# Rounding the second expert matrices from DRAM straight into their DRAM copy, without bounce buffers

### What is the reference?

```python
def _L0_attn_ref(hs, ...):           # hs [8, 2048, 1024], one batch element per core
    q, k, v = (silu(causal_dwconv(hs @ W.T, w)) for W, w in ...)   # 4 heads of 256
    beta, gamma, mix = sigmoid(hs @ Wb.T), sigmoid(hs @ Wdec.T), sigmoid(hs @ Wmix.T + mix_bias)
    o_d = delta_rule_chunkwise(l2norm(q), l2norm(k), v, beta)      # state of 256x256 per head
    o = (1.0 - mix) * o_d + mix * ema(v, gamma)
    return (rms_norm(o) * onorm_w) @ Wo.T

def _L0_ffn_ref(x, choice_w, w1, w2):     # w1 [8, 1024, 2048], w2 [8, 2048, 1024]
    probs = softmax(einsum('bsd,ed->bse', x, choice_w))
    G, I = top_k(swapaxes(probs, -1, -2), 512)       # 512 tokens for each expert
    x_in = take(x, I)
    h = silu(einsum('bekd,edf->bekf', x_in, w1))
    x_mlp = einsum('bekf,efd->bekd', h, w2)
    return zeros_like(x).at[b_idx, I].add(G[..., None] * x_mlp)

x = layernorm(x + _L0_attn_ref(x, ...))
x = layernorm(x + _L0_ffn_ref(x, ...))
```

### What was edited?

GpSimd's queue rounds each quarter of a second matrix from `w2` in DRAM straight into `w216` in DRAM: 28 transfers of 1 MB written, two per unit, in place of 56 of 512 KB, four per unit. The bounce buffers, SyncE's 56 stores and the semaphores for them go; GpSimd no longer waits before a rounding. SyncE waits for all 28 at one place, before its loads of the copy. With the 8 KB (per partition) of bounce buffers gone, the tiles allocated after them lie elsewhere in the arena.

```diff
-NPC = 56
+NPC = 28
...
-    g.d["bnc"] = [ar.alloc(f"bnc{i}", 2048, U) for i in range(2)]
...
 def sp_out(g, Y):
     Y.wait_ge(g.pe_V.sem, g.pe_V.at(NU - 1, 1))
-    for i in range(2):
-        Y.wait_ge(g.d_bs[i].sem, g.d_bs[i].at(NPC - 2 + i))
...
 def sp_moe(g, Y):
-    for i in range(2):
-        Y.wait_ge(g.d_bs[i].sem, g.d_bs[i].at(NPC - 2 + i))
...
     for x in (6, 7):
         sp_stage(g, Y, x)
+    Y.wait_ge(g.d_cast.sem, g.d_cast.at(NPC - 1))
     for Q in range(4, 4 * E):
         load_w2(g, Y, Q)
...
-def chunk_of(w, x):
-
-    j = x % 8
-    return w[1 + x // 8][j // 2][:, 2048 * (j % 2):2048 * (j % 2 + 1)]
-
-
 def pool_cast(g, P, x):
-    if x >= 2:
-        P.wait_ge(g.d_bs[x % 2].sem, g.d_bs[x % 2].at(x - 2))
-    P.dma_start(out=g.bnc[x % 2], in_=chunk_of(g.w2, x)).then_inc(g.d_bl[x % 2].sem, g.d_bl[x % 2].up(x))
+
+    e, q = divmod(x + 4, 4)
+    P.dma_start(out=g.w216[e][q], in_=g.w2[e][q]).then_inc(g.d_cast.sem, g.d_cast.up(x))
...
             n, k = x[1:]
-            if k % 2 == 1 and 4 * n < NPC:
-                pool_cast(g, P, 4 * n + k // 2)
+            if k in (1, 5) and 2 * n < NPC:
+                pool_cast(g, P, 2 * n + k // 4)
...
 def sp_program(g, Y):
-    for x in range(NPC):
-        Y.wait_ge(g.d_bl[x % 2].sem, g.d_bl[x % 2].at(x))
-        Y.dma_start(out=chunk_of(g.w216, x), in_=g.bnc[x % 2]).then_inc(g.d_bs[x % 2].sem, g.d_bs[x % 2].up(x))
     sp_out(g, Y)
     sp_moe(g, Y)
     sp_final(g, Y)
```

More of the change, by code:

```diff
@@ L83 @@
     ("pe_o", 1), ("v_o", 1), ("a_sum", 1), ("p_rms", 1), ("pe_ot", 1), ("a_ot", 1), ("p_wo", 1),
-    ("pe_wo", 1), ("v_res", 1), ("v_bn", 1), ("v_mv", 1), ("p_ln", 1), ("d_out", 16), ("d_op", 16), ("v_il", 1), ("d_gy", 16), ("d_fo", 16), ("v_rs", 1),
+    ("pe_wo", 1), ("v_res", 1), ("v_bn", 1), ("v_mv", 1), ("p_ln", 1), ("d_out", 16), ("d_op", 16), ("v_il", 1), ("d_cast", 16), ("d_gy", 16), ("d_fo", 16), ("v_rs", 1),
     ("a_x1b", 1), ("a_x1f", 1), ("pe_xp", 1), ("a_xf", 1), ("pe_lg", 1), ("v_lg", 1), ("a_exp", 1), ("v_r2", 1),
@@ L88 @@
 ]
-SLOTS = [("d_hs", 4), ("d_w", 6), ("d_bl", 2), ("d_bs", 2), ("d_res", 6), ("d_x1b", 4), ("d_x1f", 6), ("d_w1", 6),
+SLOTS = [("d_hs", 4), ("d_w", 6), ("d_res", 6), ("d_x1b", 4), ("d_x1f", 6), ("d_w1", 6),
          ("d_ga", 4), ("d_w2", 6), ("d_e0", 3), ("d_sc", 4), ("d_fl", 8)]
```

### Where does the old version spend its time?

How to read it: one execution, slowest core, us unless ns; L and a number is a source line. 1 busy time by engine, 2 the same in 40 slices (tenths; PEclk the granted TensorE clock), 3 DMA queues, 4 the chain that set the end, 5 groups by cost and what they waited for, 6 DMA issues and landing times.

```text
span 1126.6 us, 20991 instructions; the slowest of 8 cores (1103.9 to 1126.6 us)
## 1 busy us (share of the span) xinstructions
PE 976.1 (87%) x6351; PEld 524.2 (47%) x6471; DVE 503.8 (45%) x1186; ACT 529.0 (47%) x877; POOL 314.7 (28%) x419
## 2 busy tenths in 40 slices
PE   3988979899989999989702899999999999999981
PEld 1455545556555656545402344444444444444430
DVE  3456656667666667776657222120202020202362
ACT  2566657666656766778844312222221212131351
POOL 1123334444544432222101232031303021231134
PEclk9999999999999999999955899999999999999996
DMA  9986988976887775336785999999898989893894
GB/s 249 170 158 138 158 179 168 180 178 151 155 183 168 156 160 138 123 124 235 250 291 216 276 163 208 218 213 213 172 227 159 231 153 240 145 296 94 291 347 163
DMA packets 48602, 217.95 MB, mean 193 GB/s; under 512 B 6133, under 2 KB 6133, under 8 KB 39152
## 3 DMA queue, kind: packets, MB, share of 16 engines
q0 software_dynamic: 23728, 101.46, 50.8%
q1 hardware_dynamic: 24768, 115.15, 29.5%
HBM read 219.50 MB, written 67.11 MB: 254 GB/s over the span
## 4 chain that ended last, share of the span: by engine, by line
PE 64%; DMA 17%; issue 6%; DVE 5%; POOL 3%; ACT 3%; SPq 1%; DVEq 0%; POOLq 0%; ACTq 0%; another core or an unknown queue 0%
PE ps L1390 17%; PE ps L1414 17%; PE ps L516 9%; DMA w<-AR 6%; DMA AR<-w 5%; PE ps L561 3%; PE ps L1026 3%; DMA AR<-accd 2%; PE ps L593 2%; PE ps L796 1%; PE ps L786 1%; DMA AR<-wkT 1%; PE ps L1336 1%; DMA AR<-hsT 1%; DVE AR L1232 1%
## 5 line engine op out<-in xcount | busy, mean ns | idle before, releaser
L1390 PE MATMUL ps<-AR 128*128 128x512 bf16 x1000 | 226.4, 382 | 13.0 <-ACT AR L1488 11.6
L1414 PE MATMUL ps<-AR 128*128 128x512 bf16 x969 | 216.6, 379 | 1.2
L516 PE MATMUL ps<-AR 128*128 128x512 bf16 x753 | 180.2, 382 | 1.3 <-issue 0.4
L1390 PEld LDWEIGHTS ps<-AR 128*128 128x128 bf16 x1024 | 93.3, 98 | 121.3 <-issue 15.8
L1524 ACT ACTIVATE AR<-ps 128x512 bf16<-128x512 f32 x128 | 76.1, 597 | 155.5 <-PE ps L1390 153.2
L1414 PEld LDWEIGHTS ps<-AR 128*128 128x128 bf16 x992 | 95.7, 98 | 111.3
L1488 ACT ACTIVATE AR<-ps 128x1024 bf16<-128x1024 bf16 x32 | 32.7, 1023 | 188.7 <-PE ps L1336 188.5
L516 PEld LDWEIGHTS ps<-AR 128*128 128x128 bf16 x768 | 71.8, 98 | 72.8 <-issue 2.8
L1454 DVE TENSOR_SCALAR AR<-ps,gcol 128x512 f32<-128x512 f32 x48 | 33.8, 746 | 144.7 <-PE ps L1414 144.7
L1567 POOL DMA_INDIRECT accd<-AR,idxc x24 | 38.1, 1586 | 152.6 <-DVE AR L1454 104.0
L550 DVE CAST AR<-ps 128x512 bf16<-128x512 f32 x96 | 65.8, 686 | 30.6 <-PE ps L516 30.3
(11 more groups left out here) (184 smaller groups left out, 1511.8 us busy)
## 6 DMA issues: line engine op xcount, KB each, us to landing
AR<-w POOLq DMA_DIRECT2D x56, 512.0 KB, 7.4
w<-AR SPq DMA_DIRECT2D x56, 512.0 KB, 4.2
AR<-w POOLq DMA_DIRECT2D x28, 1024.0 KB, 19.4
AR<-w SPq DMA_DIRECT2D x28, 1024.0 KB
AR<-w SPq DMA_DIRECT2D x8, 2048.0 KB, 16.0
AR<-hs SPq DMA_DIRECT2D x16, 512.0 KB, 4.9
accd<-AR SPq DMA_DIRECT2D x16, 512.0 KB, 3.4
AR<-accd SPq DMA_DIRECT2D x16, 512.0 KB, 11.1
```

Source lines behind the costliest of these rows:

```text
L516: mm = T.matmul(ps[:, 0:512], w[:, kk, 128 * (i % 2):128 * (i % 2 + 1)], g.hs_fm[b][:, 512 * kk:512 * (kk + 1)], start=(kk == 0), stop=(kk ...
L1390: mm = T.matmul(ps[:, 0:512], w1[:, kk, 128 * (m % 4):128 * (m % 4 + 1)], xe[:, KTOP * kk:KTOP * (kk + 1)], start=(kk == 0), stop=(kk == 7))
L1414: mm = T.matmul(pss[nh][:, 0:512], g.h_fm[kk][:, 128 * tm:128 * (tm + 1)], w2[:, kk % 4, 512 * nh:512 * (nh + 1)], start=(kk == 0), stop=( ...
```

### How fast was the old version?

| | before |
|---|---|
| time, median of 3 | 1126.85 us |
| span of the profiled execution (slowest core) | 1126.6 us |
| spans of the 8 cores | 1103.9 to 1126.6 us |
| TensorE (PE) busy | 976.1 us, 87% |
| GpSimd (POOL) busy | 314.7 us, 28% |
| GpSimd's DMA queue (q0) | 101.46 MB, 50.8% of 16 engines' span |
| SyncE's DMA queue (q1) | 115.15 MB, 29.5% of 16 engines' span |
| chunk rounded into a bounce buffer, 512 KB, x56 | 7.4 us from issue to landing |
| bounce buffer stored in the copy, 512 KB, x56 | 4.2 us from issue to landing |
| share of the chain that ended last in these stores and in loads of the w matrices | 5.7% and 5.4% |

### What happened to the run time?

The kernel now needs 1.2% less time.

The changed kernel takes 1113.41 us (median of 4 runs, 1112.82 to 1116.87). The kernel before, run beside it, had a median of 1129.7 us in 4 runs. The slowest of them, 1182.29 us, fell in a slower state that any of these kernels can fall into, and the ratio goes by the fast runs alone: 0.9877 with a 95% interval of 0.9854 to 0.99.

The account below looks back on a forecast made before the run. TensorE was taken to bound the attention stage, held up through VectorE by GpSimd's waits. 1126.85 us less 12 to 15 us, with 2 us kept for waits now last, gave about 1114 us, range 1103 to 1127.

Parts of the forecast that it names:

- Only the waiting that reaches VectorE counts: Attention stage: most of GpSimd's 80.3 us behind SyncE's stores costs nothing; VectorE's 16.3 us of waiting reaches the end.
- VectorE's 16 us: Attention stage: VectorE waits 16.3 us for the norm columns that GpSimd computes behind its roundings.
- TensorE's missing 12 us: Attention stage: three stretches hold 5.3, 2.1 and 4.2 us less matmul time than the full 26.25 us, about 12 us.
- The sum: Whole kernel: 1126.85 us less 12 to 15 us, with 2 us kept back, about 1114 us.
- The further 3 us: Attention stage: two of the three short stretches also had clock 0.94, costing TensorE some 3 us.
- The 2 us kept for waits that now come last: Whole kernel: 2 us of the gain held back for unnamed waits that come last after the change.
- The DRAM-to-DRAM rounding keeps up: GpSimd's queue: 2 MB per unit of about 27 us takes 12 us; even at half speed it could keep up.
- the throughput of 177 GB/s: GpSimd's rounding queue: 101.46 MB in 50.8% of the span, so 177 GB/s of output if all 16 engines work.
- The way to the other side: Slow DRAM-to-DRAM roundings delay head weights and second expert's matrices; 20 us beyond the gain, about 1145 us; over 2% slower 0.06.

### Why was the prediction right?

**The main cause.** GpSimd runs its steps in order, and the kernel before made it wait for a bounce buffer in front of each rounding; the norm columns stood behind, and VectorE and TensorE behind those. One such passage in the chain that ended last, before the change (start, us, what): the store of a bounce buffer lands, GpSimd issues the next rounding and computes the columns, and VectorE and then TensorE go on.

```profile
212.79 4.36 DMA w<-AR
217.19 0.47 issue
...
222.26 0.52 DVE AR L812 x2
224.41 0.58 PE ps L786 x4
```

The trace shows the cost on every core: VectorE's wait for those columns fell from between 7.8 and 17.1 us to 2.9 us, and on the slowest core TensorE's wait behind it fell from 12.2 us to nothing and the end of the attention units moved from 462.6 to 449.4 us. Runs that isolate the wait: 56 direct roundings without a wait took 1113.76 us; the same transfers with GpSimd waiting for the one before took 1155.56 us, with 37.5 to 44.5 us of VectorE's waiting for the columns. With stores added beside 56 direct roundings and still no wait, four cores ended their units as early as in the changed kernel (445.8 to 447.2 us); the other four were held up by something else, told below. The new places of the tiles are not the cause: the run of 1155.56 us has them too.

**Only the waiting that reaches VectorE counts: right.** GpSimd's waits of 70.7 to 92.7 us per core cost VectorE no more than 17.1 us. The prediction priced the change by VectorE's 16 us and TensorE's missing 12 us, not by GpSimd's 80.

**The sum: right, in part by luck.** A gain of 12 to 15 us less 2 us was forecast, 1114 us; 1113.41 us was measured. The 12 us of missing matmuls were TensorE's 12.2 us of waiting behind VectorE. The further 3 us were meant for the clock, as two stretches of 27 us had a granted clock of 0.94 (148 to 175 and 202 to 229 us). In the trace of the slowest core the granted clock fell to 0.50, the lower of its two levels (1.2 GHz), three times between 70 and 470 us before, each time after TensorE had stood still, and once after; each fall cost 1.7 us of full speed, so 3.4 us came back. The size was right, but the first of the two stretches is still at 0.94, and the stretch from 337 to 364 us, which the prediction didn't count, went from 0.94 to 1.00. An estimate from these rows, 12.2 and 3.4 us less the stall of 1.8 us that is left in the first stretch, gives 13.8 us, against 13.2 us measured at the end of the units.

The 2 us kept for waits that now come last fit by luck too, as the prediction named none: of 13.2 us gained at the end of the units, 11.1 us were left at the first expert. In between, the chain of the changed kernel holds 5.16 us of a residual load, which SyncE may issue only when the units' convolutions are done:

```profile
449.88 5.16 DMA AR<-hs
```

(This row is from the changed kernel's chain that ended last: start, us, what.) VectorE waits 2.5 us for it on this core. Four of the cores wait for it after the change (1.9 to 2.6 us), one did before (2.1 us). The span of this core ends 14.6 us sooner, as its expert stage took 3.5 us less in this execution; as a mean of the eight cores all that follows the units took the same time (661.4 us before, 660.9 us after).

**The DRAM-to-DRAM rounding keeps up: right, with a loose figure.** No row of before had one. The queue's busy share for the same bytes went from 50.8% to 51.1%, so it is no busier; a 1 MB rounding lands in 9.8 us, two per unit of 27 us. That is longer than the 6 us that the throughput of 177 GB/s gave for 1 MB. The share is a rough measure of the path, as it also goes by how the transfers are issued: 56 direct roundings of 512 KB took 56.1% of a span of 1109.1 us when issued freely and 50.1% of 1152.9 us one at a time.

**The way to the other side, late weights behind slow roundings: not in this kernel, but real.** The key weights land in 13.4 us (12.8 before). With stores added beside 56 direct roundings and no wait on GpSimd, they took 45.4 us, TensorE waited up to 8.9 us for them, and the kernel took 1122.21 us.

**What the prediction left out.** It gave the stores' traffic no price. In the kernel before that is what the trace says: no TensorE wait on a load of weights in the units. But the bounce wait also held the roundings back. Free roundings beside stores overfill the DMA engines and return 8.5 us of the gain, so in these runs the whole gain needed both: no wait, and no stores. That price is not the old traffic's: the added stores are smaller (414 KB against 512 KB), but they come on top of roundings that write to DRAM themselves, so DRAM is written 90.85 MB instead of 67.11 MB, and SyncE's queue is busy for 35.8% of 16 engines' span, against 29.5% before. The Trainium skill, in "DMA: Bandwidth & Descriptors", section "Issuing engines are not separate DMA queues", says that transfers issued by different engines share the same 16 DMA engines and interleave. The runs agree: SyncE's stores raised the landing of GpSimd's 512 KB roundings from 10.9 to 42.9 us.

**Larger transfers brought no time.** 28 roundings of 1 MB and 56 of 512 KB gave the same time, 1113.41 and 1113.76 us. The Trainium skill, in "DMA: Bandwidth & Descriptors", section "Rules for kernel authors", asks for at least 1 MiB per DMA, on 128 partitions, for the most bandwidth. The queue's share agrees, 51.1% with 1 MB and 56.1% with 512 KB; the time doesn't show it. Bandwidth was not the limit in the changed kernel's units: in four stretches of 27 us the DMA share was 0.41 to 0.80.

**What stays open.** Bounce buffers with more depth, which would ease the wait with the old transfers left, weren't tried: of the arena's 99,936 elements per partition 136 are free during the attention, and two more buffers take 4096. Nor was the wait put behind the norm columns instead of in front of them. No run takes the wait away and leaves the old transfers as they were; that the old stores cost nothing by themselves rests on the trace of the kernel before and on the four cores that kept their pace beside the added stores. A stall of 1.8 us at 156 us on one core of the changed kernel has no named releaser.

### What carries over to other kernels?

A wait for a DMA in the program of an engine that runs its steps in order is paid by whatever stands behind it, so price it by the waits that the next engine shows for that engine's other results (16 us here), not by its own idle time (80 us). When such a wait goes, ask what it was holding back: transfers that are issued freely can fill the DMA engines, and the loads behind them may become the new last wait (45.4 us to land here, with stores beside them). A copy that needs no engine to touch it can go from DRAM to DRAM in one transfer, which takes the buffer, the second transfer and the handshake away together.

### What did the runs show of the hardware?

- A rounding from float32 to bfloat16 within DRAM, 512 KB written, landed in 5.9 us (median) with one in flight, in 10.9 us with nothing holding them back, and in 42.9 us with SyncE's stores added beside them; 1 MB landed in 9.8 us.
- Behind roundings that had piled up in the same queue, 512 KB of key weights landed in 45.4 us, against 13.4 us in the changed kernel.
- A wait of some microseconds also cost clock. In the run with the stores and no wait, TensorE stood still on one core from 343.8 to 348.7 us for weights; the granted clock then fell from 1.00 to 0.50 (1.2 GHz) and was back at 1.00 (2.4 GHz) by 353 us. Over the 27 us stretch that makes 0.94. In the changed kernel such a fall followed a stall of 1.8 us.
